# Order of the stages within a step of the edge stream, on TensorE and VectorE

**Trace summary.** One profiled execution on the slowest core, in us unless ns is written; L12 is line 12 of the kernel. 1 busy time (PEld: TensorE's weight loads), 2 busy tenths in 40 slices (PEclk: granted clock), 3 DMA queues, 4 the chain that ended last, 5 costly groups with the idle time before them and its releaser, 6 DMA issues.

```text
span 1067.3 us, 19976 instructions
## 1 busy us (share of the span) xinstructions
PE 835.3 (78%) x4388; PEld 697.4 (65%) x4389; DVE 632.9 (59%) x2073; ACT 451.0 (42%) x1063; POOL 577.8 (54%) x556
## 2 busy tenths in 40 slices
PE   6954878955766676576678931799999999999995
PEld 6812444644654465465556721699999999999995
DVE  6524455656666576566666668456566565656553
ACT  4323243564456446544655822234344243443331
POOL 1177777777777767777776000634443544434332
PEclk9987898987888788788888965899999999999998
DMA  7775666565455445445554150352533422222221
GB/s 238 214 245 186 192 194 183 142 197 151 133 140 142 133 133 142 128 132 141 140 147 133 60 202 4 106 130 39 119 68 89 112 50 40 40 40 40 40 40 20
DMA packets 81140, 128.79 MB, mean 121 GB/s; under 512 B 21356, under 2 KB 56689, under 8 KB 80577
## 3 DMA queue, kind: packets, MB, share of 16 engines
q0 software_dynamic: 30720, 69.90, 27.5%
q1 hardware_dynamic: 43145, 51.59, 15.6%
q10 hardware_dynamic: 7200, 6.56, 1.8%
HBM read 106.86 MB, written 17.86 MB: 117 GB/s over the span
## 4 chain that ended last, share of the span: by engine, by line
PE 52%; issue 15%; DVE 12%; POOL 8%; DMA 6%; DVEq 5%; POOLq 1%; ACT 1%; SPq 0%; ACTq 0%
PE bank L1237 14%; PE bank L1311 14%; PE bank L1350 5%; POOL early L780 5%; PE bank L1201 4%; PE bank L1340 2%; DVEq L588 2%; DMA early<-ztab,early 2%; PE bank L1357 2%; PE bank L1083 2%; POOL out_rows L824 2%; DMA out_rows<-late,slot_rows 2%; PE bank L1168 2%; PE bank L1165 2%; PE bank L1136 2%
## 5 line engine op out<-in xcount | busy, mean ns | idle before, releaser
L780 POOL DMA_INDIRECT early<-ztab,early x416 | 398.9, 959 | 180.0 <-issue 175.7
L1311 PE MATMUL bank<-split_w,operands 128*128 x1344 | 237.4, 325 | 3.5 <-issue 1.7
L1237 PE MATMUL bank<-early,W 128*128 128x258 f32 x832 | 233.7, 434 | 2.9 <-DVE W L1584 2.4
L1311 PEld LDWEIGHTS bank<-split_w,operands 128*128 128x128 f32 x1344 | 212.8, 189 | 10.0 <-issue 8.0
L1237 PEld LDWEIGHTS bank<-early,W 128*128 128x128 f32 x832 | 173.6, 218 | 53.1 <-issue 21.6
L831 POOL DMA_INDIRECT xg<-ttab,slot_rows x56 | 57.7, 1031 | 229.9 <-DVE late L1866 178.1
L982 ACT ACTIVATE W<-early 128x128 f32<-128x128 f32 x208 | 91.1, 485 | 127.9 <-PE bank L1237 121.1
L1201 PE MATMUL bank<-ident,early 128*16 128x128 f32 x104 | 24.7, 387 | 148.1 <-DVE early L1567 148.1
L1201 PEld LDWEIGHTS bank<-ident,early 128*16 128x16 f32 x104 | 10.5, 122 | 160.0 <-DVE early L1567 80.7
L824 POOL DMA_INDIRECT out_rows<-late,slot_rows x56 | 89.0, 1589 | 33.8 <-DVE late L1866 16.1
L1052 ACT ACTIVATE late<-bank 128x384 f32<-128x384 f32 x56 | 27.5, 491 | 188.1 <-PE bank L1311 188.1
(11 more groups left out here) (232 smaller groups left out, 1322.2 us busy)
## 6 DMA issues: line engine op xcount, KB each, us to landing
W<-in_wt SPq DMA_DIRECT2D x26, 512.0 KB, 4.3
W<-in_experts SPq DMA_DIRECT2D x40, 266.5 KB, 2.8
early<-ztab,early POOLq DMA_INDIRECT x416, 2.8
W<-in_experts SPq DMA_DIRECT2D x3, 2132.0 KB, 12.1
early<-in_x SPq DMA_DIRECT2D x26, 128.0 KB, 2.1
early<-ztab SPq DMA_DIRECT2D x25, 128.0 KB
early<-late SPq DMA_DIRECT2D x25, 128.0 KB
out_rows<-early ACTq DMA_DIRECT2D x25, 128.0 KB, 2.0
```

What stands on the lines that cost most here:

```text
L780: nc.gpsimd.indirect_dma_start(out=zg[:, k * KG + c, :], out_offset=None, in_=ztab, in_offset=bass.IndirectOffsetOnAxis(ap=src_here[:, k / ...
L1237: last = mm(ps[2 + k // 2 % 2][:, 0:ZR], prob_hot[:, k % 3, c * P:(c + 1) * P], zg[:, k * KG + c, :], start=(k % 2 == 0 and c == 0), stop= ...
L1311: last = mm(bank[:, 0:n], x[:, (k % 2 * KC + c) * P:(k % 2 * KC + c + 1) * P], split_w[:, bass.ds(at + (part + w + c * H), n)], start=(i = ...
```

**Starting point.**

| | before |
|---|---|
| time, median of 3 runs | 1067.54 us (1067.43 to 1072.38) |
| profiled execution, its own time | 1069.51 us |
| its span | 1067.3 us |
| PE busy | 835.3 us, 78% of the span |
| PEld busy | 697.4 us, 65% |
| DVE busy | 632.9 us, 59% |
| ACT busy | 451.0 us, 42% |
| POOL busy | 577.8 us, 54% |
| granted TensorE clock, 300 to 400 us | 0.81 |
| granted TensorE clock, 600 to 1067 us | 0.94 |
| POOL busy, 300 to 400 us | 72.59 us |
| POOL busy, 400 to 500 us | 75.04 us |

**Computes.**

```python
z = h @ W_func.T
e = leaky_relu(concat([z[edge_src], z[edge_dst], w]) @ W_att.T)[:, 0]
m = segment_max(e, edge_dst)
e_exp = exp(e - m[edge_dst])
denom = segment_sum(e_exp, edge_dst)
alpha = e_exp / denom[edge_dst]
agg = segment_sum(alpha[:, None] * z[edge_src], edge_dst)
h_new = where(deg > 0, h @ W_self.T + agg, h)
x = x + relu(h_new)          # then layernorm, router, top-2 experts (w1, w3, w2), residual
```

**Modification.** It changes the order of the entries in two lists and nothing else. On TensorE `weighted` (lag 8) and the finishing stages of the tiles now stand ahead of `mirror_back`, `runs_T` and `score_rows_of`. On VectorE `add_sums` (lag 9) moves from fifth place to first and `runs` (lag 5) from first to fifth. Lags, buffers, waits and work are the same.

```diff
-                run(pe, GROUPS, AHEAD, PEEL, [(4, score_rows_of), (8, weighted), (6, mirror_back),
-                                              (SETTLED + 11, tiled(share_behind)), (SETTLED + 13, tiled(node_parts)),
-                                              (SETTLED + 19, tiled(hn2_T)), (SETTLED + 21, tiled(logits_of)),
-                                              (5, runs_T), (0, later_scores)])
+                run(pe, GROUPS, AHEAD, PEEL, [(8, weighted), (SETTLED + 21, tiled(logits_of)), (SETTLED + 19, tiled(hn2_T)),
+                                              (SETTLED + 13, tiled(node_parts)), (SETTLED + 11, tiled(share_behind)),
+                                              (6, mirror_back), (5, runs_T), (4, score_rows_of), (0, later_scores)])
...
-                run(dve, GROUPS, AHEAD, PEEL, [(5, runs), (7, largest), (0, plus_s1), (7, shifted_down), (9, add_sums),
+                run(dve, GROUPS, AHEAD, PEEL, [(9, add_sums), (7, largest), (7, shifted_down), (0, plus_s1), (5, runs),
                                                (0, s2_at), (SETTLED + 9, tiled(settled_den)),
```

**Outcome.** Slower: a run takes 1.4% more time than it did.

The kernel became slower: 1084.7 us in the median of 9 runs (1080.9 to 1088.63) against 1070.38 us of 10 runs of the kernel before on the same chips, a ratio of 1.0138 with a 95% interval of 1.0117 to 1.0160. The profiles are of one execution each: their spans differ by 17.6 us, the medians by 14.3 us.

What follows compares the result with a forecast made beforehand. The TensorE-VectorE loop and GpSimd's serial gathers, both about 20 us per four groups, were taken as bounds. Saving 6 us of GpSimd idle time, with drain effects cancelling, gave 1067.5 - 6 = 1061.5, predicted as 1062 us, range 1056 to 1068.5.

Steps and rivals of the forecast that it cites:

- a shorter loop between TensorE and VectorE: Score loop in the edge stream: summing one of two groups, 2.7 us, leaves the loop in every batch.
- at most 7.6 us: GpSimd's pauses between first and last gather: only 7.6 us could be won, of which 6 were expected.
- a pause rounded to 0.30 us: Smallest pause before a GpSimd gather, taken as fixed: 415 x 0.30 = 124.5 us that cannot be won.
- an estimate of 2 us against the drain: Behind the last gather: finishing the last tiles, with newer ones waiting for older ones, costs 2 us.
- cancel a gain: Behind the last gather: one group's sum, 1.85 us, leaves the chain, offset by an estimated 2 us loss.
- the strongest way to the other side: Last four tiles: transposes wait behind an older tile's chain, 3 us each, 12 us, giving 1073 us; slower had chance 0.1.
- at least 20.0 us for four groups: GpSimd in the stream: 16 gathers, each 0.949 us busy plus a 0.30 us pause, set this minimum.

**Why the prediction was wrong.**

The forecast was 1062 us, a gain of 0.5%; the kernel came out 1.4% slower. Two prices of the forecast failed, and neither alone explains the result. The larger is that of the gathers: VectorE's new order made one gather of each batch wait, 14.5 us in sum, and with a wait behind VectorE's scan, which brings the gathers back to their old length, the kernel took 1070.25 us, a ratio to the kernel before of 0.9989 and not 1.0138. The other is that of the drain, the time from the start of the last gather to the end of the stream: it grew by 11.6 us where 2 us were allowed for it, and with TensorE's finishing stages put back into their old order the ratio was 1.0038. Against the two stand 9.0 us of idle time that GpSimd lost, more than was forecast.

**What bounds the stream: right, and underrated.** The forecast said that GpSimd issues gathers with little more than their fixed pauses, that a shorter loop between TensorE and VectorE would remove the rest, and that at most 7.6 us were in it, of which it took 6. With TensorE's new list alone the last gather started at 570.2 us and not at 581.4, so 11.2 us were won; GpSimd's idle time behind the first gather fell by 9.0 us (from 132.1 to 123.1), and the rest lies in slightly shorter gathers (397.3 us in sum against 398.9) and an earlier start. In the full change the same 9.0 us of idle time disappeared. The bound of 7.6 us came from a pause rounded to 0.30 us: 415 pauses of 123.1 us in all are 0.297 us each, so nothing more than the pauses was left.

**The drain: a step that failed.** The forecast set an estimate of 2 us against the drain for stages that now wait for older tiles, and let it cancel a gain. It measured 11.6 us. With the four finishing stages put back into their old order on TensorE, all else changed, the time between the last gather and the end of the stream fell from 55.1 to 42.8 us, and the ratio to the kernel before from 1.0138 to 1.0038. The mechanism lies in one pair. An engine works through its list strictly in order. Before, the next tile's self and function matmuls (`node_parts`) directly followed the transposes of this tile, and ran while ScalarE copied the transposed rows that the router's matmul needs. With the router's matmul ahead of them they wait for that copy, VectorE waits for them, and the next transposes wait for VectorE: what had overlapped became one ring, a chain in which each step waits for the one before, of 5.3 us for a tile at the full clock (607.50 to 612.78 us in the kernel with the wait behind the scan) against 3.5. Moving the router's matmul alone back behind that pair, with the wait behind the scan kept, brought 3.6 us a tile. On top came the clock: the granted clock fell from 1.00 to 0.50 at about 623 us, and those four-plus-four matmuls took 3.8 us (624.27 to 628.03) where they had taken 2.1 (613.77 to 615.83), so the last two full tiles took 7.5 and 7.9 us. By these rows the clock's part is about 5 us of the 11.6, an estimate (7.5 + 7.9 - 2 x 5.3). The clock fell at 623.7 us in the kernel before as well, when the stream was all but over; with the finishing stages in their old order behind the new sums it stayed at 1.00 to 630 us. That TensorE's longer waits alone brought it down is not shown. The forecast did name this route, as the strongest way to the other side with 12 us for it, which is what the drain cost, and gave slower a chance of 0.1. But even that route ended at 1073 us, for it had no price for the gathers. The error here was to price the drain by a guess: the rows of the drain showed a ring of 3.5 us a tile with TensorE's stages in it, and writing that ring down in the new order would have shown at least the copy and its wait of 0.9 us and the router's 0.6 us entering it for each tile.

In the body of the stream the same ring costs nothing: with the finishing stages in either order GpSimd idled for 123 us behind its first gather and the last gather started at 587.0 or 587.9 us. A tile has the 20 us of a batch there; the ring only shows where no gather sets the pace.

**The gathers' own length: the larger step that failed.** The forecast took the 0.95 us of a gather as fixed when it put at least 20.0 us for four groups, and for VectorE's list it had no cost at all. With that list alone the gathers summed to 408.7 us against 398.9 before, and the kernel was slower by 0.54%. In the full change they summed to 413.4 us: one gather of each batch took up to 1.93 us, and 14.5 us more of busy time ate the 9.0 us of idle time that were saved. The scan, 1.21 us long, had been followed by a register load and a wait for the gathers, and was now followed directly by a tensor_tensor whose inputs are ready. An extra instruction ahead of the scan changed nothing (ratio 1.0140). A wait behind the scan, which only keeps VectorE from issuing on while it runs, brought the gathers back from 413.4 to 397.4 us, the last gather from 587.0 to 571.7 us, and the ratio to 0.9989.

The kind of contention has a rule in the Trainium skill, page "SBUF — State Buffer", section "Who interferes with whom": a VectorE instruction with two inputs in SBUF contends with a GpSimd instruction that reads SBUF. By the section "Terms" of the same page of the Trainium skill, the ports that they share are held for the full instruction. The runs agree that such an instruction behind the scan can hold a gather, but not on for how long: a 0.29 us tensor_tensor cost the gather 0.9 us. Nor does running at the same time suffice: in the kernel before, two instructions with two SBUF inputs (0.13 and 0.31 us long) ran inside a gather that took its usual 0.95 us.

**The sum.** With both costs taken out, by the wait behind the scan and the router's matmul put behind `node_parts`, the kernel took 1059.98 us against 1071.31 us, a ratio of 0.9898. So the rest of the change does bring 1%, more than the 0.5% of the forecast; the full change lost more by two neighbours that moved with it. Which of the moved entries brings the 1% no run separates, but TensorE's list alone brought the last gather 11.2 us forward.

**What to carry to other kernels.**

When the order of stages on one engine changes, write down for each pair that swaps whether the one now in front waits for another engine's answer to something that this engine has just sent; if it does, everything behind it waits as well. Check this for the end of a pipeline apart from its body, since the body may be paced by another engine that hides it, as the gathers did here. Where GpSimd's gathers set the pace, look at what VectorE issues directly behind a long instruction, and take the length of a gather as something that VectorE's order can change.

**What the runs showed of the hardware.**

A VectorE instruction that stands directly behind a long one can hold a gather on GpSimd before it starts itself. Beside a 1.21 us scan that was directly followed by a tensor_tensor with both inputs in SBUF, a gather that started 0.28 us or more into the scan took 1.06 to 1.97 us and ended about 2.25 us behind the scan's start, and one that started within 0.23 us of the scan's start took 0.94 or 0.95 us. With a wait in between, gathers at the same places took 0.94 or 0.95 us. One reading that fits these lengths is that the tensor_tensor takes a lock when it is issued, while the scan still runs. A held gather ends 0.83 us behind the tensor_tensor's end (330.44 + 2.25 against 331.57 + 0.29), 0.12 us less than its usual 0.95 us, so an estimate is that the lock stops a gather only in about its first 0.12 us of work and leaves one that is past them alone. This is argued and not shown, since only the wait was tried: whether an instruction with one input, or none in SBUF, would hold the gather too, stays open. Before, a tensor_tensor with two SBUF inputs also started right at the scan's end, and the gathers inside the scan took at most 1.16 us; that the register load and the wait ahead of it delayed its issue is read from the program, and no run separated them.
